# Reading a finished group's sums ahead of the next group's first cast

### What does this kernel compute?

```python
def layer(h, w_self, w_neigh):
    neigh = A @ h
    return relu(h @ w_self.T + neigh @ w_neigh.T)

# A = adj as float
x = layernorm(x + (x + A @ x))
x = layernorm(x + layer(layer(x, w_self_0, w_neigh_0), w_self_1, w_neigh_1))
```

### What does the change do?

VectorE's read of the sums of group s-1 is taken out of `norm_stats` and made a step of its own, which stands ahead of its cast of the first chunk of group s. The row statistics stay behind that cast. Before, the order was cast, read, statistics; now it is read, cast, statistics. For the last group there is no cast between them, and nothing changes. No other engine's program is touched.

```diff
-            def norm_stats(s):
+            def read_sums(s):
 
                 r = rows[:, s * GT:(s + 1) * GT, :]
                 dve.wait_ge(pass1_done, s + 1)
                 link(nc.vector.scalar_tensor_tensor(r, r, two_sx, sums1[:, :, 0:D], ALU.mult, ALU.add))
                 nc.vector.tensor_tensor(r, r, sums1[:, :, D:2 * D], ALU.add).then_inc(pass1_read, 1)
+
+            def norm_stats(s):
+
                 dve.wait_ge(pass1_read, s + 1)
                 for t in range(GT):
                     ins = nc.vector.bn_stats(stats[:, t, :], rows[:, s * GT + t, :])
@@ -749,6 +752,8 @@
                     n = s * CHUNKS + c
+                    if s and c == C_STATS:
+                        read_sums(s - 1)
                     if n >= EARLY:
                         cast(n)
                     if s and c == C_STATS:
                         norm_stats(s - 1)
@@ -757,6 +762,7 @@
+            read_sums(GROUPS - 1)
             norm_stats(GROUPS - 1)
             normalize(GROUPS - 1)
             split_g0_lo(GROUPS - 1)
```

### What does the profiler show before the change?

How to read it: one execution, slowest core, us unless ns; L and a number is a source line. 1 busy time by engine, 2 the same in 40 slices (tenths; PEclk the granted TensorE clock), 3 DMA queues, 4 the chain that set the end, 5 groups by cost and what they waited for, 6 DMA issues and landing times.

```text
span 401.2 us, 7103 instructions
## 1 busy us (share of the span) xinstructions
PE 374.1 (93%) x2808; PEld 280.1 (70%) x2808; DVE 236.4 (59%) x688; ACT 112.7 (28%) x165; POOL 0.9 (0%) x8
## 2 busy tenths in 40 slices
PE   0696999999999999999999999999999999999993
PEld 0384867667686776857744764455988888888882
DVE  4756353272613526134243588836359999999986
ACT  3654543443433424433401311014101000000010
POOL 0000000000000000000000000000000000000000
PEclk9998999999999999999999999999999999999998
DMA  7999999999899797957400000002030000000000
GB/s 294 421 416 418 421 424 415 427 396 396 319 407 380 288 393 289 373 202 289 168 26 0 2 2 0 0 2 65 41 105 29 2 28 26 29 2 26 29 34 22
DMA packets 13424, 76.28 MB, mean 190 GB/s; under 512 B 1488, under 2 KB 2512, under 8 KB 4944
## 3 DMA queue, kind: packets, MB, share of 16 engines
q1 hardware_dynamic: 12096, 73.67, 46.4%
q10 hardware_dynamic: 1296, 2.16, 1.4%
HBM read 71.63 MB, written 4.19 MB: 189 GB/s over the span
## 4 chain that ended last, share of the span: by engine, by line
PE 84%; DMA 7%; DVE 6%; SPq 1%; ACT 1%; issue 1%; DVEq 0%
PE ps L575 28%; PE ps L506 25%; PE ps L470 23%; DMA a<-in_adj_t 7%; PE ps L523 4%; PE ps L490 2%; PE ps L497 2%; PE ps L481 1%; DVE rows L719 1%; DVE a L676 1%; DVE rows L691 1%; DVE rows L692 1%; DVE rows L846 1%; DVE stats L695 1%; SPq L257 0%
## 5 line engine op out<-in xcount | busy, mean ns | idle before, releaser
L470 PE MATMUL ps<-xparts,a 128*128 128x256 f16 x1024 | 122.6, 278 | 8.2 <-ACT a L334 3.8
L470 PEld LDWEIGHTS ps<-xparts,a 128*128 128x128 fp8e4 x1024 | 101.3, 100 | 31.1 <-issue 8.2
L506 PE MATMUL ps<-a,gparts 128*128 128x512 fp8e4 x512 | 116.2, 379 | 0.0
L575 PE MATMUL ps<-stage,a 128*128 128x256 f16 x1024 | 112.6, 273 | 0.3 <-DVE rows L846 0.3
L575 PEld LDWEIGHTS ps<-stage,a 128*128 128x128 fp8e4 x1024 | 100.1, 98 | 12.3 <-DVE rows L846 0.6
L506 PEld LDWEIGHTS ps<-a,gparts 128*128 128x128 f16 x512 | 49.8, 98 | 55.9 <-issue 2.9
L846 DVE SCALAR_TENSOR_TENSOR rows<-ps,inv,rows 128x128 f32<-128x128 f32 x128 | 44.5, 347 | 6.2 <-PE ps L575 6.1
L334 ACT ACTIVATE a<-stage 128x1024 fp8e4<-128x1024 int32 x42 | 43.3, 1049 | 16.7 <-DMA stage<-in_adj_t 16.6
L676 DVE CAST a<-stage 128x1024 fp8e4<-128x1024 int32 x42 | 27.9, 685 | 17.2 <-DMA stage<-in_adj_t 17.1
L431 ACT ACTIVATE std<-mv,cols 128x1 f32<-128x1 f32 x32 | 9.4, 295 | 98.7 <-DVE mv L859 98.7
L726 DVE SCALAR_TENSOR_TENSOR gparts<-ps,scale,gparts 128x512 f16<-128x512 f32 x8 | 6.0, 751 | 48.9 <-ACT gparts L355 48.9
(11 more groups left out here) (67 smaller groups left out, 203.4 us busy)
## 6 DMA issues: line engine op xcount, KB each, us to landing
stage<-in_adj_t SPq DMA_DIRECT2D x42, 1024.0 KB, 8.7
a<-in_adj_t SPq DMA_DIRECT2D x22, 1024.0 KB, 9.8
rows<-in_x SPq DMA_DIRECT2D x4, 512.0 KB, 5.7
x_dram<-rows ACTq DMA_DIRECT2D x8, 256.0 KB, 6.8
xparts<-x_dram SPq DMA_DIRECT2D x2, 1024.0 KB, 4.9
out<-rows SPq DMA_DIRECT2D x7, 256.0 KB, 2.0
out<-rows SPq DMA_DIRECT2D x4, 64.0 KB, 1.6
w1t_sb<-in_w_t SPq DMA_DIRECT2D x1, 128.0 KB, 15.9
```

The lines of the kernel that those rows point to most:

```text
L470: mm = pe.matmul(sums1[:, t, :], a8[:, s, j, t * P:(t + 1) * P], xparts[:, j, :], start=(j == 0 and t % 2 == 0), stop=(j == TILES - 1), sk ...
L506: mm = pe.matmul(ps[:, acc_bank(g), :], gparts[:, j, part * D:(part + 1) * D], a8[:, g, j, :], start=(first and j == jg * GT and part == 0 ...
L575: mm = pe.matmul(ps[:, P3_BANKS[t % 4], part * 2 * D:(part + 1) * 2 * D], a8[:, t // GT, j, (t % GT) * P:(t % GT + 1) * P], g1parts[:, j, ...
```

### How long did it take before?

| | |
|---|---|
| median of 3 runs | 402.85 us |
| profiled execution, its time | 402.96 us |
| its span in the trace | 401.2 us |
| PE busy | 374.1 us (93%) |
| DVE busy | 236.4 us (59%) |
| ACT busy | 112.7 us (28%) |
| pass 1 on PE (line 470) | 15.2 to 203 us, 122.6 us busy |
| share of PE in the chain that ended last | 84% |
| share of DMA in that chain | 7% |

### What was predicted before the run?

The prediction took TensorE, busy for 93% of the span, as the bound. Its terms -0.7 (group 1), +0.7 and +0.7 (groups 2 and 3) summed to +0.7 us: 403.6 us, 8 times in 10 between 402.2 and 405.2.

### What happened to the run time?

Change in run time: +0.27%.

The kernel with the change takes 403.45 us (median of 11 runs, 402.93 to 404.11), the one before 402.36 us (11 runs, 401.96 to 402.94; the first three of it had given 402.85): the ratio is 1.0027, with a 95% interval of 1.0019 to 1.0035. That is +1.09 us, slower by a little and clear of noise. The profiled execution took 403.45 us with a span of 401.6 us; the one of before took 402.96 us with 401.2 us. So the two traces are only 0.4 us apart where the medians are 1.1 us apart, which has to be explained too.

What follows compares the result with a forecast made beforehand.

Steps and rivals of the forecast that it cites:

- TensorE starts 0.7 us later, twice: At groups 2 and 3 VectorE's cast falls behind the read, so the first chunk is ready at 82.1 instead of 81.4.
- The wait it named: TensorE's wait at the first chunk of groups 2 and 3: one block of pass 2 covers only 1.89 of 2.2 us.
- 0.7 us saved at the first handover: Into group 1 the read runs while the chunk loads; the cast ends near 35.3 instead of the read at 35.9.
- From group 4 on nothing: From group 4 on two blocks of pass 2, 3.62 us, cover the 2.2 us with room; no change expected.
- thin slack that was named for group 7: In group 7, with three slots, the DMA row's slack for slots freed later is thin, perhaps half a microsecond.
- The strongest way to the other side: The shorter stop at 33 to 36 us keeps TensorE's clock up: up to 1.7 us more back, about 401.9 us.

### Why the prediction's time came out, and which of its terms were wrong

In pass 1 TensorE multiplies chunk after chunk, eight to a group of rows. VectorE casts half of each chunk for it and, between its casts, reads a finished group's sums and normalises the rows; TensorE may start the next group only behind that read. Ahead of some chunks TensorE first runs blocks of pass 2, the second multiplication, and each chunk is loaded from memory into a slot before it is cast. "The read" below starts with line 691.

- **The cause of the outcome, shown.** VectorE's cast of a group's first chunk had been done long before, while VectorE waited 1.1 to 4.6 us for the sums. With the change it falls between the arrival of the sums and everything that hangs on them at groups 2 and 3: TensorE's first chunk, and VectorE's statistics, normalisation and next casts. Each of the two groups is 0.48 us longer (24.07 to 24.55 us in the trace). With the read put ahead at these two groups alone the kernel took 403.34 us, +0.98 us over 402.36, of the +1.09 us of the whole change.

- **"TensorE starts 0.7 us later, twice": right in kind, mis-sized.** The first chunk starts 0.56 us later (2.17 us behind the read instead of 1.61), and the group costs 0.48 us. The prediction added the cast's own length, 0.69 us. Before, the statistics started 0.72 us behind the start of the read's second half (80.73 to 81.45), for whose result they wait. After, the cast starts 0.60 us behind it (80.66 to 81.26) and the statistics 0.60 us behind the cast (81.26 to 81.86), neither with anything left to wait for: 0.60 + 0.60 - 0.72 = 0.48 us. The Trainium skill, "VectorE: DVE Perf Modes", section "The DRAIN you can't avoid", found the same time for a row of copies with and without semaphores between them, so that a semaphore costs nothing extra, and adds that a next operation that is not held starts earlier. The trace bears out the second half and not the first: an operation of 0.69 us is followed after 0.60 us where nothing is waited for and after 0.72 us where the next one waits for its result.

- **The wait it named was not the one that set the time.** The prediction put the cost at the first chunk, where one block of pass 2 (1.89 us) covers too little, and said of the statistics and following casts only that they slide as well. The delay at the first chunk is there, 0.56 us. But TensorE waited in both kernels for VectorE's second cast of the group (the cast ends 3.37 us behind the read before and 3.84 after, and TensorE's second chunk starts 0.14 or 0.15 us behind that) and then 0.60 us for the third, so VectorE's stream of read, statistics, casts and normalisation set TensorE's pace by itself: the third chunk started 6.02 us behind the read before and 6.50 after, and the delay at the first chunk was hidden in front of it. With the old order and a spare cast behind the read the first chunk was on time and the kernel still took 403.22 us, +0.86. With the normalisation moved behind the third cast, so that the wait for that cast was gone, the read ahead cost 1.02 us all the same (401.90 against 400.88 us), as the second cast still set the second chunk's start. By the traces the first chunk's delay alone would be worth at most 0.41 us; no run has it without the delay of the casts.

- **"0.7 us saved at the first handover": the step that failed.** The trace of before had shown a real wait there: the chunk's load landed at 33.84 us, after the sums. The prediction took it for the kernel's usual course and for time that stays saved. (Its sum is also a little off: the sums at 32.9, the read of 1.47 and the cast of 0.69 us end at 35.1, not 35.3.) Neither holds. The load landed between 32.3 and 32.7 us in five of the seven other traces, too early for the cast to hold up the read by more than 0.1 us, and at 33.8 to 33.9 us in two. Where it lands early the read ahead even starts TensorE later, as at groups 2 and 3: TensorE's stop was 2.21 us in the two traces with it and 1.66 to 1.68 us in three without. Neither way stays in the time, since the loads hold TensorE again ten microseconds later: with the first chunk begun at 34.51 us in one trace and at 36.15 us in another, the fifth chunk began at 44.70 and 44.82 us, and the sums of group 1 were read from 55.38 and 55.50 us. With the read ahead at group 1 alone the kernel took 402.24 us, 0.12 us less than before, within the noise.

- **Why the two traces show less than the medians.** In the profiled execution of before, TensorE's granted clock was down to half, the 1.2 GHz level, in the whole stretch from 37 to 39 us, after the stop of 3.22 us; after a stop of 3.17 us in the kernel with the spare cast it stayed at 2.4 GHz. The rows of both, before first, for the same stretch (columns: the stretch and its length, busy time of each engine with the number of instructions, then PE clock, DMA share, GB/s):

```profile
37.00:39.00 2.00, 2.00 (x12) 1.41 (x10) 1.86 (x11) 0.86 (x3) 0.00 (x0) 0.50 1.02 426
```

```profile
37.00:39.00 2.00, 2.00 (x19) 1.58 (x18) 1.86 (x11) 0.86 (x3) 0.00 (x0) 1.00 1.03 430
```

  TensorE then came to the transposition of the rows only at 42.97 us, so that ScalarE copied the result before it cast the chunk that had landed at 43.61, and the sums of group 1 were read from 55.88 us, against 55.20 to 55.50 in six other traces. That execution took 402.96 us, where the median is 402.36. The change's own execution had the same slow clock (0.50 from 37 to 39 us) but had begun 0.86 us earlier, and lost nothing by it (55.33 us). The pair of traces thus shows -0.55 us in group 1 that the medians do not have: -0.55 + 0.48 + 0.48 is the 0.4 us between them.

- **"From group 4 on nothing": right by the medians, with an exception.** Two blocks of pass 2 (3.62 us) covered the read and the cast; groups 4 to 6 took 74.39 us before and 74.40 us after. With the read ahead at groups 4 to 7 alone the kernel took 402.46 us, +0.10, within the noise. The thin slack that was named for group 7 is real: ScalarE's cast of its fifth chunk was over 1.9 us before TensorE's start of it in the kernel before and 0.34 us with the change, and in one profiled execution of 403.42 us, with the read ahead at groups 4 to 7, the load came too late and the group took 24.04 instead of 23.07 us.

- **The strongest way to the other side**, a clock that stays up at 37 us and gives back up to 1.7 us, is what five of the eight profiled executions have anyway, in both orders. It is no gain of the change, whose own profiled execution had the slow clock. Nor did the clock rise over all runs: the mean granted clock of the 11 executions with the change was 0.9935, that of the 33 of before that ran beside the experiments 0.9947. And with the read in its old place at group 1 the slow clock cost less than that: the sums of group 1 were read from 55.69 and 55.88 us in the two traces with it, 55.20 to 55.50 in four without.

That 403.6 us was forecast and 403.45 measured is luck in two ways. The terms' errors cancelled in part: -0.7 + 0.7 + 0.7 = +0.7 us was forecast, and the runs show about 0 + 0.48 + 0.48 us, with a tenth from the last groups that is within the noise; the whole was +1.09 us. And the +0.7 us was added to 402.85 us, the median of three runs, where eleven runs gave 402.36: from there the forecast would have been 403.1 us.

### What carries over to other kernels?

When an in-order engine waits for a result, the work that it did before the wait was free; moving that work behind the wait puts it into the chain, even if what it jumps ahead of is the more urgent step. Before a wait seen in one trace is counted as a saving, look for the next place where a slower supplier (here the loads) holds the same engine, and whether the wait is there in a second execution. And where one engine feeds another several times in a row, look at all of these waits: the first is not always the one that sets the time. Taking one away may only bring up the next, which is as close behind.

### What did the runs show of the hardware that was not expected?

- On VectorE an independent operation started 0.60 us behind the start of one of 0.69 us, a dependent one 0.72 us behind it; ordering independent work between a producer and its reader hides that 0.12 us.
- The granted clock of TensorE fell to half (0.50, the 1.2 GHz level) for about 3 us between 35.8 and 40.4 us in three of the eight profiled executions, and not by the length of the stop alone: after stops of 3.22, 3.10 and 2.21 us it fell, after stops of 3.17 and 2.21 us in two others it did not.
